# A graph-attention layer on eight cores: a later start of the adjacency's transfers, a tail split in halves, and a sigmoid from exponential and logarithm

## The diff under test

GpSimd now waits for group 4 of `x` before it issues the adjacency. In ScalarE's queue the squares for the guard and two corrections move ahead, and the mean's column and row are picked up later than before. VectorE makes the masks' weights before the column `iq`, and its second batch of columns is spread differently over the masks. TensorE's late products are ordered anew; those of group 7, and the low ones of group 6, are split in two column halves, the second of which goes to a bank of its own, and VectorE adds it. The tail works by halves of two tiles, each output tile in its own bank, in a listed order. The roots and the inverse length come from one logarithm and exponentials at 0.5 and -0.5 on ScalarE, the latter in place of a power on GpSimd. The sigmoid is exp(-ln(1 + exp(-l))) in place of a tanh, its squares are made as exp(-2 ln(1 + exp(-l))) for three tiles, and the load of the table with tanh is gone. Cut to its core:

```diff
-ADJ_AFTER = 1
+ADJ_AFTER = 4
...
-        pOut = [bk[:, 0:HALF * F].rearrange("p (t f) -> p t f", f=F) for bk in bank[6:8]]
+        pOut = [bank[b][:, 0:F] for b in (6, 7, 5, 1)]
+        pMax, pRest = bank[7][:, 0:P], bank[4][:, 0:HALF * P]
...
-            def powers(turn):
-                pool.wait_ge(Xs_ready, turn + 1)
-                pool.tensor_tensor(invl[:, :], Xs[:, :], power[:, 1, :], ALU.pow).then_inc(invl_ready, 1)
+            def norms(turn):
+                pool.wait_ge(act_s2_ready, 3 * turn + 1)
                 pool.wait_ge(s2_ready, turn + 1)
-                pool.tensor_tensor(nn[:, :], s2[:, :], power[:, 0, :], ALU.pow).then_inc(nn_ready, 1)
+                pool.tensor_tensor(nn[:, 0:HALF], s2[:, 0:HALF], power[:, :], ALU.pow).then_inc(nn_ready, 1)
+                pool.wait_ge(act_s2_ready, 3 * turn + 3)
+                pool.tensor_tensor(nn[:, HALF:], s2[:, HALF:], power[:, :], ALU.pow).then_inc(nn_ready, 1)
...
             weights_of(0)
+            weights_squares()
             squares(5)
             high(6)
             keep_zT(5)
+            squares(6)
             high(7)
-            squares(6)
+            corrections(0)
             keep_zT(6)
             lengths(1)
             roots(1)
             keep_zT(7)
             logarithms(1)
-            corrections(0)
+            corrections(1)
             weights_of(1)
-            for g in range(1, SPLIT):
-                corrections(g)
-            act.wait_ge(w_in, 16)
-            act.activation(wsq_junk[:, :], wg_s[:, 1:1 + PROBES], ACT.Square, accum_out=wsq[:, :]).then_inc(wsq_ready, 1)
+            corrections(2)
+            corrections(3)
             for b in range(2):
                 act.wait_ge(probed, PARTS[b + 1])
                 act.activation(probe_sq[:, batch(b), :], pProbe[b][:, :, TERMS:COLS], ACT.Square).then_inc(
                     probe_squared, 1)
             corrections(4)
+            mean_column(0)
+            corrections(5)
+            corrections(6)
             mean_row(0)
-            for g in range(SPLIT + 1, GROUPS):
-                corrections(g)
+            corrections(7)
...
+                def copies():
+                    act.wait_ge(summed, 2 * turn + 1)
+                    for t in range(HALF):
+                        act.activation(aggS[:, t * P:(t + 1) * P], pAgg[:, t * P:(t + 1) * P],
+                                       ACT.Copy).then_inc(agg_ready, 1)
+                    act.activation(aggS[:, HALF * P:], pAgg[:, HALF * P:], ACT.Copy).then_inc(rest_kept, 1)
+                def exponential(t):
+                    act.wait_ge(rden_ready, OWN * turn + t + 1)
+                    act.activation(m[:, t, :], pOut[t], ACT.Exp, scale=rden[:, t:t + 1]).then_inc(ex_ready, 1)
+                def square(t):
+                    act.wait_ge(e_ready, OWN * turn + t + 1)
+                    act.activation(junk[:, t, 1:F], e[:, t, 1:F], ACT.Square,
+                                   accum_out=s1[:, t:t + 1]).then_inc(act_s1_ready, 1)
+                def root_logarithms(half):
+                    act.wait_ge(X_ready, 2 * turn + half + 1)
+                    step.start(act.activation(lnX[:, half, :, :], X[:, half, :, :], ACT.Ln))
+                def roots_of(half):
+                    step.end()
+                    act.activation(X_roots[:, half, :, :], lnX[:, half, 0:2, :], ACT.Exp, scale=0.5).then_inc(roots_ready, 1)
+                    act.activation(invl[:, half, :], lnX[:, half, 2, :], ACT.Exp, scale=-0.5).then_inc(invl_ready, 1)
+                def logarithm(half):
+                    act.wait_ge(U_ready, 2 * turn + half + 1)
+                    act.activation(elw[:, half_of(half)], U[:, half_of(half)], ACT.Ln).then_inc(elw_ready, 1)
+                def decay_of(t):
+                    act.wait_ge(ef_ready, 2 * turn + t // HALF + 1)
+                    act.activation(decay[:, t, 1:F], e[:, t, 1:F], ACT.Exp, scale=ef[:, t:t + 1]).then_inc(decayed, 1)
+                def inverse_logarithms(half):
+                    act.wait_ge(decayed, OWN * turn + (half + 1) * HALF)
+                    act.activation(m[:, half_of(half), 1:F], decay[:, half_of(half), 1:F], ACT.Ln,
+                                   bias=1.0).then_inc(logs_made, 1)
+                def sigmoids(half):
+                    act.wait_ge(logs_made, 2 * turn + half + 1)
+                    act.activation(sig[:, half_of(half), 1:F], m[:, half_of(half), 1:F], ACT.Exp,
+                                   scale=-1.0).then_inc(sig_ready, 1)
+                def sigmoid_squares(t):
+                    act.wait_ge(logs_made, 2 * turn + t // HALF + 1)
+                    act.activation(decay[:, t, 1:F], m[:, t, 1:F], ACT.Exp, scale=-2.0,
+                                   accum_out=s2[:, t:t + 1]).then_inc(act_s2_ready, 1)
+                def norm_exponentials(half):
+                    act.wait_ge(nn_ready, 2 * turn + half + 1)
+                    act.activation(eep[:, half_of(half)], nn[:, half_of(half)], ACT.Exp)
+                    act.activation(een[:, half_of(half)], nn[:, half_of(half)], ACT.Exp, scale=-1.0).then_inc(exp_ready, 1)
+                copies()
+                exponential(0)
+                exponential(1)
+                exponential(2)
+                square(0)
+                exponential(3)
+                square(1)
+                square(3)
+                root_logarithms(0)
+                roots_of(0)
+                logarithm(0)
+                root_logarithms(1)
+                roots_of(1)
+                decay_of(0)
+                decay_of(1)
+                logarithm(1)
+                inverse_logarithms(0)
+                decay_of(2)
+                sigmoids(0)
+                decay_of(3)
+                sigmoid_squares(0)
+                inverse_logarithms(1)
+                sigmoid_squares(2)
+                sigmoid_squares(3)
+                norm_exponentials(0)
+                sigmoids(1)
+                norm_exponentials(1)
...
-                chain.start(dve.tensor_copy(zhi[:, q, 0], iq[:, q]))
-                yield
-                chain.end()
-                dve.tensor_tensor(zlo[:, q, 0], iq[:, q], zhi[:, q, 0], ALU.subtract).then_inc(iq_ready, 1)
-                yield
                 dve.wait_ge(p_ready, b + 1)
                 chain.start(dve.scalar_tensor_tensor(w[:, q], pp[:, q], W_SCALE, c[:, q], ALU.mult, ALU.mult))
                 yield
                 chain.end()
                 dve.tensor_copy(whi[:, q], w[:, q]).then_inc(w_ready, 1)
+                yield
+
+                chain.start(dve.tensor_copy(zhi[:, q, 0], iq[:, q]))
+                yield
+                chain.end()
+                dve.tensor_tensor(zlo[:, q, 0], iq[:, q], zhi[:, q, 0], ALU.subtract).then_inc(iq_ready, 1)
...
-            run(masks_of(1))
-            run(masks_of(2), second)
-            run(masks_of(3), second, second)
+            run(masks_of(1), islice(second, 2))
+            run(masks_of(2), islice(second, 3))
+            run(masks_of(3), islice(second, 4))
+            some(second, 1)
             corrections(0)
+            some(second, 4)
+            run(masks_of(4), second)
             for _ in second:
                 pass
-            run(masks_of(4))
             corrections(1)
-            run(masks_of(5))
+            run(masks_of(5), checks)
...
+                def second_half():
+                    dve.wait_ge(rest_kept, turn + 1)
+                    dve.wait_ge(summed, 2 * turn + 2)
+                    dve.tensor_tensor(aggS[:, HALF * P:], aggS[:, HALF * P:], pRest, ALU.add).then_inc(agg2_ready, 1)
...
+                empty(0)
+                second_half()
+                inverse(0)
+                empty(1)
+                inverse(1)
+                units(0)
+                inverse(2)
+                units(1)
+                inverse(3)
+                units(2)
+                bounds(0)
+                square(2)
+                units(3)
+                sums(0)
+                bounds(1)
+                factors(0)
+                sums(1)
+                factors(1)
+                sigmoid_squares(1)
+                results(0)
+                results(1)
...
+            def last_part(half, t, features, start, stop):
+                own = slice(half * HALF * P, (half + 1) * HALF * P)
+                return pe.matmul(pRest if half else pAgg[:, own], features[:, t, :], mask[:, t, own],
+                                 start=half == 1 and start, stop=stop)
+            def last_high(half):
+                pe.wait_ge(probe_squared, 1)
                 for t in range(TILES - GT, TILES):
-                    last = neighbours(t, zlo2[:, t, :], mask[:, t, :], False, t == TILES - 1)
-                last.then_inc(summed, 1)
+                    pe.wait_ge(masks_ready, t + 1)
+                    last_part(half, t, zhi, t == TILES - GT, False)
+            def last_low(half, n):
```

(224 more changed lines are left out.)

5 lines of the change are left out of this document (removed).

## What the kernel has to compute

```python
h = jnp.maximum(_layernorm(x), 0.0)
logx = logmap0(h)                       # arccosh(h0) * y / |y|, y = h[:, 1:]
tmp = concat([0, logx[:, 1:] @ W_gcn])
h = logmap0(proj(expmap0(tmp))) @ W_att
e = h @ a_att[:F] + (h @ a_att[F:]).T
att = softmax(where(adj > 0, e, -9e15), axis=1)
emb = proj(elu(att @ h))
out = x + expmap0(sigmoid(logmap0(emb)))
```

## Baseline

| what | value |
|---|---|
| median of 3 runs (lowest to highest) | 67.78 us (67.18 to 68.33) |
| profiled execution, its own time | 67.83 us |
| its span on the slowest core | 66.0 us (cores 62.9 to 66.0) |
| busy: PE / DVE / ACT / POOL | 34.9 / 45.2 / 40.7 / 11.3 us |

### One profiled run, no edit

One profiled execution on the slowest core, in us unless ns is written; L12 is line 12 of the kernel. 1 busy time (PEld: TensorE's weight loads), 2 busy tenths in 40 slices (PEclk: granted clock), 3 DMA queues, 4 the chain that ended last, 5 costly groups with the idle time before them and its releaser, 6 DMA issues.

```text
span 66.0 us, 1070 instructions; the slowest of 8 cores (62.9 to 66.0 us)
## 1 busy us (share of the span) xinstructions
PE 34.9 (53%) x290; PEld 20.7 (31%) x290; DVE 45.2 (68%) x211; ACT 40.7 (62%) x144; POOL 11.3 (17%) x32
## 2 busy tenths in 40 slices
PE   0001486837176249989963499999997800000000
PEld 0001275625153223963310235534553600000000
DVE  0099599999982999999999998006903298244820
ACT  2409789999993693989789960159704333890100
POOL 4239930000040000000120000028000000506000
PEclk9999999999999999999999955999999996555555
DMA  0899999999999999999997000000000000000040
GB/s 0 241 153 252 277 302 154 192 203 190 168 190 184 164 166 169 146 174 181 186 159 139 2 10 0 0 0 0 5 0 0 0 0 0 0 10 10 5 148 16
DMA packets 2889, 6.92 MB, mean 105 GB/s; under 512 B 320, under 2 KB 832, under 8 KB 2880
## 3 DMA queue, kind: packets, MB, share of 16 engines
q0 software_dynamic: 1152, 4.19, 39.1%
q1 hardware_dynamic: 1584, 2.49, 14.2%
q10 hardware_dynamic: 144, 0.13, 0.6%
HBM read 10.75 MB, written 0.26 MB: 167 GB/s over the span
## 4 chain that ended last, share of the span: by engine, by line
DVE 29%; DMA 25%; PE 23%; issue 8%; SPq 5%; POOL 3%; ACT 1%; POOLq 1%; DVEq 0%; ACTq 0%
DMA sb_xs<-x 25%; PE bank L803 17%; DVE sb_arena L561 8%; SPq L204 4%; DVE sb_arena L442 3%; DVE sb_z L423 2%; PE bank L895 2%; DVE sb_e L678 2%; POOL sb_invl L256 2%; PE bank L900 1%; PE bank L808 1%; DVE sb_res L718 1%; DVE sb_pairs L417 1%; POOL sb_nn L258 1%; DVE sb_zpairs L430 1%
## 5 line engine op out<-in xcount | busy, mean ns | idle before, releaser
L789 PE MATMUL bank<-sb_id,sb_arena 128*128 128x128 f16 x64 | 8.1, 310 | 9.3 <-DVE sb_arena L442 9.2
L803 PE MATMUL bank<-sb_arena 128*128 128x512 f16 x32 | 10.4, 453 | 1.1 <-DVE sb_arena L561 1.0
L561 DVE TENSOR_SCALAR sb_arena<-sb_raw,sb_whi 128x512 f16<-128x512 bf16 x32 | 10.3, 350 | 0.1
L417 DVE BATCH_NORM_STATS2 sb_pairs<-sb_xs 128x6 f32<-128x256 f32 x16 | 6.4, 420 | 5.4 <-DMA sb_xs<-x 5.4
L322 ACT ACTIVATE sb_zlo<-sb_arena,sb_delta 128x128 f16<-128x128 f16 x32 | 9.7, 386 | 0.0
L789 PEld LDWEIGHTS bank<-sb_id,sb_arena 128*128 128x128 f16 x64 | 6.4, 142 | 9.7 <-issue 6.3
L803 PE MATMUL bank<-sb_arena,sb_zlo 128*128 128x512 f16 x32 | 8.8, 411 | 0.3 <-DVE sb_zlo L566 0.3
L295 ACT ACTIVATE sb_arena<-sb_z 128x127 f32<-128x127 f32 x28 | 8.2, 293 | 0.0
L289 ACT ACTIVATE sb_zT<-bank 128x1024 f16<-128x1024 f16 x8 | 8.1, 1008 | 0.2 <-PE bank L789 0.2
L423 DVE TENSOR_SCALAR sb_z<-sb_xs,sb_pairs 128x128 f32<-128x128 f32 x32 | 7.8, 281 | 0.0
L283 ACT ACTIVATE sb_arena<-sb_z 128x512 f16<-128x512 f32 x8 | 5.0, 624 | 4.3 <-DVE sb_z L423 4.3
(11 more groups left out here) (131 smaller groups left out, 53.7 us busy)
## 6 DMA issues: line engine op xcount, KB each, us to landing
sb_raw<-adj POOLq DMA_DIRECT2D x8, 512.0 KB, 19.9
sb_xs<-x SPq DMA_DIRECT2D x7, 256.0 KB, 6.7
sb_w_all<-weights SPq DMA_DIRECT2D x1, 257.0 KB, 6.3
out<-sb_res SPq DMA_DIRECT2D x2, 128.0 KB, 2.3
sb_xs<-x ACTq DMA_DIRECT2D x1, 128.0 KB, 2.7
sb_xs<-x SPq DMA_DIRECT2D x1, 128.0 KB, 2.5
```

The costliest lines, as they stand in the source:

```text
L417: dve.bn_stats(pairs[:, k, :], pair(xs, k, 0)).then_inc(stats_ready, 1)
L561: dve.tensor_scalar(mask[:, t, :], raw[:, t, :], 0.0, whi[:, t:t + 1], ALU.is_gt, ALU.mult).then_inc(masks_ready, 1)
L789: last = pe.transpose(pZT[g % 2][:, n * P:(n + 1) * P], split[:, g * GT + k, half, :], id16[:, :])
L803: return pe.matmul(pAgg[:, :], features, edges, start=start, stop=stop)
```

## Measured

Change in run time: -4.8%.

The kernel after takes 64.25 us (median of 4 runs, 64.19 to 64.38) beside 67.58 us for the kernel before in the same comparison: ratio 0.952, 95% interval 0.945 to 0.960, so 3.3 us faster. The profiled execution took 64.20 us with a span of 62.4 us on the slowest core (61.0 to 62.4).

What follows compares the result with a forecast made beforehand. Bound by x's DMA, which VectorE awaits, up to 21.0 us, with DMA busy to about 36 us, then by VectorE and then TensorE. 67.8 - 3.0 (earlier x) - 0.3 (orders) - 0.5 (tail) = 64.0 us, range 62.0 to 66.5.

Steps and rivals of the forecast that it cites:

- The earlier x takes 3 us off the start of TensorE's last stretch.: At the front, holding the adjacency back moves x forward; about 3 of VectorE's 5.4 us idle come off TensorE's last stretch.
- The last adjacency still lands near 36 us.: In the DMA transfers, the total stays, so the last adjacency lands near 36 us, before its masks are needed.
- The forecast's way to the other side: Adjacency starts 5 us later, last masks wait 3 us, tail's ScalarE queue adds 1.5: 69.3 us; slower by over 2%: 0.06.
- The other orders give 0.3 us.: In the queues, moving the masks' weights ahead and picking up the mean late give perhaps 0.3 us.
- The first eight wide products of TensorE's last stretch ran at a lower clock.: On TensorE from 37.67 us, the first eight wide products took 3.14 us, twenty later ones 4.42, so lower clock first.
- The tail nets 0.5 us.: Split last products start some 1.5 us earlier and a 1.28 us table load goes; sigmoid costs it back; net gain 0.5.
- The forecast's 4.5 us for the sigmoid's new instructions: In the tail, ScalarE's exponentials and logarithms take about 4.5 us at 0.32 us a tile, replacing four tanh of 1.27.

## Looking back

### Why the prediction's time held, and its main step did not

The forecast was 64.0 us (62.0 to 66.5) and 64.25 us was measured, beside 67.58 us before, but the largest term of the sum was given to the wrong edit. That the sum came out is luck: 3.0 us were put down to an edit that is worth nothing measurable, and the edit that is worth most, 1.9 us, was not in the sum.

**The main cause.** In the kernel before TensorE stood still for 2.05 us, at 35 to 37 us on the slowest core, for a one-column product whose operand, the sum of squares of the probe weights, ScalarE made behind twelve corrections; on half of the cores the clock then stood at 0.50 for 3.4 to 3.5 us, so that eight wide products took 3.1 us where twelve take 2.8 us at full clock. The change moves the squares and their product ahead. With that alone the kernel before went from 67.00 to 65.10 us; with that alone taken back the kernel after went from 64.25 us (0.952 of the kernel before) to 65.70 us (0.978). By the last product's distance from the first mask the wait cost 1.6 us and the lower clock another 1.3 to 1.4 us where it fell. The new tail, added to the early squares, gives the rest of the gain: from 65.10 us (0.972 of the kernel before) to 64.06 us (0.955).

**"The earlier x takes 3 us off the start of TensorE's last stretch."** This step failed. The later adjacency alone gave 66.86 us beside 67.00 us (ratio 0.996, 0.991 to 1.002), and the kernel after without it took 63.67 us, 0.6 us less. The 5.4 us of waiting for x that the sum began with were those of the slowest core, and 3.3 us of them are the first wait, which the change does not shorten (3.2 to 3.8 us from core to core, before and after); on six of the eight cores of the kernel before the waits were 3.3 to 4.0 us in all, so there was next to nothing to win. The Trainium skill (Trainium Kernel Development and Optimization, Key Constraints) says that transfers issued from all queues run on the same 16 engines and interleave. The traces fit this on the few cores where x came late: over the profiles of all kernels tried, six of 40 cores with the early adjacency waited 4.4 to 5.6 us for x in all, and none of 24 with the late one waited over 4.3 us. Such a core can set the time, but no gain from it shows in the times above.

**"The last adjacency still lands near 36 us."** This failed too. The last one landed at 41.5 to 42.1 us on six cores and at 39 us on the other two, where it had been 36.5 to 37.0 us; on the slowest core the DMA engines stood idle from 12.5 to 14.1 us. VectorE waited 0.9 to 1.3 us for the adjacency on the six, and on five of them the last product ended 24.0 to 24.2 us after the first mask, where it took 23.4 us with the early adjacency. So the step cost these cores 0.6 to 0.8 us. The forecast's way to the other side had this mechanism with a wait of 3 us. Its 69.3 us do not follow as worded, as 67.8 + 3 + 1.5 is 72.3; they do if the 3 us that x was to gain are kept.

**"The other orders give 0.3 us."** The term named the masks' weights and the late mean and left out the squares, which are worth 1.9 us. The new orders without the squares give nothing: with the early adjacency, the early squares and the new tail in both, the last product ended 23.4 us after the first mask without them and with them, and the times were 64.06 us (0.955 of the kernel before) and 63.67 us (0.950), less apart than the comparison can show. They and the later adjacency together give nothing that can be measured either: 64.06 us without both, 64.25 us (0.952) with both.

**"The first eight wide products of TensorE's last stretch ran at a lower clock."** This was read rightly, but not asked further: what had the engine done before? It had stood still for 2.05 us. In the profiles of all kernels tried, the clock fell in this stretch on 17 of the 32 cores that had such a wait, and on none of the 32 that had not. The Trainium skill (TensorE: Matmul & The Clock Gate, Part 1: The HAM clock gate) says that the array runs at 2.4 GHz or, after it was idle, at 1.2 GHz, and that how much one and the same kernel loses to it varies from run to run. The traces agree: the granted clock stood at 0.50, and the same wait of 2.05 us lowered it on four cores of eight.

**"The tail nets 0.5 us."** Near what the cores gain on average, but by other terms. From the last product to the last result 1.5 us are saved (13.15 to 11.65 us); 0.5 us are given back because output products now stand ahead of the last products, and 0.7 us because the span ends later after the last result, two terms that the forecast did not have. The forecast's 4.5 us for the sigmoid's new instructions should be 4.8 us by its own pace (fifteen tiles at 0.32 us); they took 4.5 us on the slowest core. Tried alone the tail gave 67.05 us beside 67.00 us. Added to the early squares it took 0.3 us off the mean core, and 1.0 us off the median time; most of the difference is likely the uneven landing of x, which was not tried apart. Which of the tail's edits saves the 1.5 us, the table load left out or the work by halves, was not tried apart.

### What to carry to other kernels

Look in each in-order queue for small operations that nothing needs soon but that wait for another queue: a one-column product can hold back all the wide ones behind it. When a row shows a lower clock, read what the engine did before it, on every core and not on the slowest alone. And size a term by the part of a wait that the change can reach, and from several cores.

### What the runs showed of the hardware

- A wait of 1.2 to 2.1 us of TensorE was followed by a granted clock of 0.50 on some cores and of 1.00 on others. With 2.0 to 2.1 us it fell on 4, 4 and 6 of 8 cores in three kernels, with 1.5 us on 3 of 8 in a fourth (it stayed up on the one core with 1.2 us), and on none in the four kernels without the wait, whose longest there was 0.5 to 0.7 us.
- With two stores of 128 KB issued 0.5 us apart the span ended 2.8 us after the last result, with two issued 1.1 us apart 3.5 us after it (medians of eight cores, in all three kernels with the old tail and all five with the new). The second store's landing accounts for 0.4 to 0.6 us of it: it came 2.4 us after its issue with the old tail, 2.8 to 3.0 us with the new. Why it lands later, and whether the spacing or something else in the tail does it, was not tried and stays open.
- A power on GpSimd took 0.70 to 0.72 us for two columns and 1.05 to 1.13 us for four.
